# Grouped convolution and a 2048 x 2048 linear layer with LoRA on eight cores: the last eight row blocks as Strassen products in pairs

## The diff under test

Blocks 8 to 15 are taken as four pairs. A pair is a 2 x 2 matrix of quarters (two row blocks, two halves of k) times a 2 x 2 matrix of quarters of h (two halves of k, 64 of the 128 columns of each sample), and is computed by seven products (Strassen in Winograd's form) in place of eight: each is 8 k-steps of three matmuls over 256 columns. VectorE makes four sums of quarters of h once (`make_t`) and four sums of weight quarters for each pair (`add_halves`); ScalarE and VectorE split these in float16 parts. Products that follow each other add up in one PSUM region; ScalarE copies intermediate states out (`copy_out`), and VectorE adds what is left (`join`). The LoRA product of blocks 0 to 13 is scaled by ScalarE into a buffer and added to the stored output by an accumulating DMA from GpSimd; blocks 14 and 15 keep the addition on VectorE. The x tiles get a slot each, which then hold h for the sums, so that loads of x wait for no slot. The diff, cut to its core:

```diff
--- before.py
+++ after.py
@@ sizes and numbering @@
-XF = 10
+XF = NP
-WS = 6
+WS = 12
+NB = 8
+NPAIR = (NOB - NB) // 2
+HC = P // 2
+LT = 3
-    + [(b, ALL) for b in range(NSPLIT, NOB - 1)] + [(NOB - 1, LOW), (NOB - 1, HIGH)]
+    + [(b, ALL) for b in range(NSPLIT, NB)]
+A11, S1, S2, S4, S3, A12, A22 = range(7)
+NPROD = 7
+T1, T2, T3, T4 = range(4)
-        W16 = sb("W16", [P, WS, 2, KB * P], F16)
+        W16 = sb("W16", [P, WS, 2, HKB * P], F16)
+        def region(j, k):
+
+            return quadrant({S1: C[:, 3, :], S4: C[:, 3, :], A12: Z}.get(k, Y[(NU + j) % 2]))
...
@@ SyncE: store(b) @@
                 sp.wait_ge(y_free, LAST[b] + 1)
-                sp.wait_ge(l_free, b + 1)
+                if b in ADDED:
+                    sp.wait_ge(l_added, b - ADDED[0] + 1)
...
@@ GpSimd @@
+            def store_lora(b):
+
+                pool.wait_ge(l_free, b + 1)
+                pool.wait_ge(stored[b % NX], 16 * (b // NX + 1))
+                nc.gpsimd.dma_start(out[rows(b), :], lt[:, b % LT * COL:(b % LT + 1) * COL], accum_op=ALU.add).then_inc(lora_in[b % LT], 16)
...
@@ ScalarE @@
+            def high_t2(i):
+
+                act.wait_ge(t_made, NT if i else 1)
+                if i:
+                    act.wait_ge(tt_lo, i)
+                nc.scalar.copy(t_half(i, 0), h_quarter(T_MADE[i])).then_inc(tt_hi, 1)
+
+            def copy_out(j, k):
+
+                act.wait_ge(p_done, NPROD * j + k + 1)
...
+                nc.scalar.copy(cx[:, i, :, c:c + HC], region(j, k)).then_inc(copied, 1)
+
+            def leave_lora(b):
+                act.wait_ge(z_ready, 2)
+                act.wait_ge(l_done, b + 1)
+                if b >= LT:
+                    act.wait_ge(lora_in[b % LT], 16 * (b // LT))
+                for t in range(NT):
+                    ins = nc.scalar.activation(lt[:, b % LT * COL + t * P:b % LT * COL + (t + 1) * P], C[:, b % 3, t * P:(t + 1) * P],
+                                               ACT.Copy, scale=linv[:, t:t + 1])
+                ins.then_inc(l_free, 1)
@@ ScalarE's order behind high_w(7, 1) @@
+            high_t2(T2)
             exp_logits()
+            high_p(0, A11)
+            high_t2(T3)
+            high_p(0, S1)
+            high_p(0, S2)
+            high_t2(T4)
             copy_zT()
+            high_p(0, S4)
+            high_p(0, S3)
+            sum_w(10)
+            high_p(0, A12)
+            high_p(0, A22)
+            sum_w(11)
+            for b in range(3):
+                leave_lora(b)
...
@@ VectorE @@
+            def add_halves(j, k):
+
+                b, c = pair_of(j)
+                if k == S1:
+                    dve.wait_ge(in_W[c % RAW], 16 * (c // RAW + 1))
+                    nc.vector.tensor_tensor(sumY, raw_half(c, 0), raw_half(c, 1), ALU.add).then_inc(s_made, 1)
...
+            def make_t(i):
+
+                q = [h_quarter(k) for k in range(4)]
+                if i == T1:
+                    nc.vector.tensor_tensor(q[0], q[0], q[2], ALU.subtract).then_inc(t_made, 1)
...
+            def low_t2(i):
+                dve.wait_ge(tt_hi, i + 1)
+                nc.vector.tensor_tensor(t_half(i, 1), h_quarter(T_MADE[i]), t_half(i, 0), ALU.subtract).then_inc(tt_lo, 1)
+
+            def join(j, k):
+
+                i, c = {S4: (0, HC), S3: (1, HC), A12: (0, 0)}[k]
+                dve.wait_ge(p_done, NPROD * j + k + 1)
+                dve.wait_ge(copied, 4 * j + {S4: 3, S3: 2, A12: 1}[k])
+                part_ = cx[:, i, :, c:c + HC]
+                nc.vector.tensor_tensor(part_, region(j, k), part_, ALU.add).then_inc(joined, 1)
@@ VectorE's order behind leave(6) @@
+            make_t(T1)
+            make_t(T3)
             low_w(6, 1)
+            make_t(T2)
+            make_t(T4)
+            leave(7)
             low_w(7, 0)
-            low_w(7, 1)
-            spread_w(9)
-            leave(7)
+            low_t2(T1)
             leave(8)
+            spread_w(8)
             logits()
             softmax()
+            low_w(7, 1)
+            low_t2(T2)
+            scale_w(8)
             leave(9)
+            low_p(0, A11)
+            low_t2(T3)
             scale_z()
+            add_halves(0, S1)
+            add_halves(0, S2)
+            low_p(0, S1)
             leave(10)
-            scale_w(8)
-            add_lora(0)
-            add_lora(1)
-            add_lora(2)
-            low_w(8, 0)
-            low_w(8, 1)
+            add_halves(0, S4)
+            add_halves(0, S3)
+            low_p(0, S2)
+            low_t2(T4)
+            low_p(0, S4)
+            low_p(0, S3)
+            low_p(0, A12)
+            low_p(0, A22)
+            spread_w(10)
             leave(11)
...
@@ TensorE @@
+            def product(j, k):
+
+                no = half_no(j, k)
+                pe.wait_ge(w_lo, no + 1)
...
+                o = region(j, k)
+                first = k in (A11, S1, A12)
+                for r in range(R):
...
+                    w0, w1 = (w16(no, i)[:, r * P:(r + 1) * P] for i in range(2))
+                    nc.tensor.matmul(o, w0, high, start=first and r == 0, stop=False, skip_group_check=not first)
+                    nc.tensor.matmul(o, w1, high, start=False, stop=False, skip_group_check=not first)
+                    mp = nc.tensor.matmul(o, w0, low, start=False, stop=r == R - 1, skip_group_check=not first)
+                mp.then_inc(p_done, 1)
@@ TensorE's order behind unit_part(10, 1) @@
             bound("z")
             unit_part(10, 2)
             turn()
             unit_part(11, 0)
-            bound("w8")
             first_loras()
             unit_part(11, 1)
             unit_part(11, 2)
-            for l in LORA_AFTER[NSPLIT + 1]:
+            for l in range(3, 6):
                 lora(l)
...
+            for l in range(6, NB):
+                lora(l)
+            for j in range(NPAIR):
+                for k in range(NPROD):
+                    product(j, k)
+                    if k == A11 and 0 < j < NPAIR - 1:
+                        bound(PAIRS[j + 1])
+                    if j and k in (A11, S1):
+                        lora(pair_of(j - 1)[k])
+                    if j == NPAIR - 1 and k in (S2, S4):
+                        lora(ADDED[k - S2])
```

More of the change, by code:

```diff
@@ L44 @@
 CAP = 2.0 ** 54
[L46 removed]
+XF = NP
 XH = 4
[L48 removed]
 RAW = 4
[L50 removed]
+WS = 12
 NX = 8
 NSPLIT = 5
+NB = 8
+NPAIR = (NOB - NB) // 2
+HC = P // 2
+QC = NT * HC
+LT = 3
 LOW, HIGH, ALL = (0, 2), (2, 4), (0, 4)
 UNITS = [(b, LOW) for b in range(NSPLIT)] + [(b, HIGH) for b in range(NSPLIT)] \
[L57 removed]
+    + [(b, ALL) for b in range(NSPLIT, NB)]
 NU = len(UNITS)
 LAST = {b: u for u, (b, ts) in enumerate(UNITS)}
+LAST.update({b: NU + b - NB for b in range(NB, NOB)})
+A11, S1, S2, S4, S3, A12, A22 = range(7)
+NPROD = 7
+T1, T2, T3, T4 = range(4)
 STEPS = [(0, 1), (1, 2), (2, 4), (4, 6), (6, 8), (8, 10), (10, 12), (12, 14), (14, 16)]
@@ L156, in adaln_ffn @@
         dull = sb("dull", [P, 2], F32)
-        Bsel = sb("Bsel", [3 * ZR, O], F32)
+        wide = sb("wide", [P, O], F32)
+        xflat = xf[:, :, :].rearrange("p n w -> p (n w)")
+        condb, ctxb, ctxs = cx[:, 0], cx[:, 1], cx[:, 0]
+        Bsel = wide[0:3 * ZR, :]
+        sumY, sumZ = wide[:, 0:HKB * P], wide[:, HKB * P:2 * HKB * P]
+        sumV = T16[:, :, :, :].rearrange("p a g w -> p (a g w)").bitcast(F32)[:, 0:HKB * P]
+        lt = T32[:, :, :].rearrange("p g w -> p (g w)")
         Y = [ctx.enter_context(nc.psum_tensor(f"Y{i}", [P, COL], F32)) for i in range(2)]
@@ L225, in adaln_ffn @@
         sm_exp = sem("sm_exp")
+        t_made = sem("t_made")
+        tt_hi = sem("tt_hi")
+        tt_lo = sem("tt_lo")
+        s_made = sem("s_made")
+        p_done = sem("p_done")
+        copied = sem("copied")
+        joined = sem("joined")
+        lora_in = [sem(f"lora_in{s}") for s in range(LT)]
+        l_added = sem("l_added")
         z_ready = sem("z_ready")
@@ L245, in h_staged @@
             a, b = STEPS[s]
-            return hs[:, a % HS * 512:(a % HS + b - a) * 512].rearrange("p (r c) -> p r c", c=64)
+            first = a // 2 * 4 * XW + a % 2 * R * 64
+            return xflat[:, first:first + (b - a) * R * 64].rearrange("p (r c) -> p r c", c=64)
         def h_part(part_, s):
@@ L257, in sums_of @@
             bank_ = Z if B_BANK[key] == "Z" else E_
-            return bank_[:, COL - NBOUND + first:COL - NBOUND + first + n]
+            return bank_[:, COL - NBOUND + first:COL - NBOUND + first + (1 if key in PAIRS else n)]
         def xcol(s):
             return s if s < 3 else 2 + STEPS[s][0] // 4
[L263 to L269, removed]
         def rows(b):
@@ L294, in adaln_ffn @@
         X_AT = {k: i + 1 for i, k in enumerate([k for k in TAKEN if k[0] in "xs"])}
-        A_AT = {k: i + 1 for i, k in enumerate(SUMS + [f"w{b}" for b in range(NSPLIT + 5, NOB)])}
+        A_AT = {k: i + 1 for i, k in enumerate(SUMS)}
         B_BANK = {k: "EZ"[i % 2] if i < BEFORE_Z else "E" for i, k in enumerate(SUMMED)}
```

(237 more changed lines are left out.)

151 lines of the change are left out of this document (93 added, 58 removed).

## What the kernel has to compute

```python
conv = lax.conv_general_dilated(x, weight, (1,), [(4, 4)], feature_group_count=4)   # x 32 x 128 x 2048, 9 taps
h = conv + einsum('nd,od->no', c, c_weight)[:, :, None] + bias[None, :, None]
y = einsum('bth,oh->bto', h, W_base) + b_base                                       # W_base 2048 x 2048
z = einsum('bth,erh->bter', h, lora_A[active])                                      # 4 experts, rank 8
alpha = softmax(log(domain_prior[active] + 1e-12) + router logits)
out = x + y + einsum('bteo,bte->bto', einsum('bter,eor->bteo', z, lora_B[active]) * 2.0, alpha)
```

## The kernel as it stood

| | |
|---|---|
| median of 3 runs | 228.26 us (227.69 to 228.43) |
| the profiled execution: its own span, slowest core | 227.3 us (cores 223.9 to 227.3) |
| granted TensorE clock, all cores | 0.999 to 1.000 |
| TensorE matmul busy | 214.3 us, 94% |
| VectorE busy | 141.0 us, 62% |
| ScalarE busy | 111.6 us, 49% |
| GpSimd busy | 12.2 us, 5% |
| chain that ended last | PE 79%, DVE 10%, issue 4%, DMA 3%, ACT 2% |
| HBM read, written | 27.36 MB, 4.19 MB |

### Profiler output for the unedited kernel

The page is one execution under the profiler, slowest core; times in us unless marked ns, Lnnn a source line. Parts: engine busy times, 40 slices in busy tenths (PEclk is TensorE's granted clock), DMA queues, the critical chain, the costliest instruction groups (busy, mean ns, idle before and its releaser), DMA issues.

```text
span 227.3 us, 4119 instructions; the slowest of 8 cores (223.9 to 227.3 us)
## 1 busy us (share of the span) xinstructions
PE 214.3 (94%) x1603; PEld 144.0 (63%) x1603; DVE 141.0 (62%) x393; ACT 111.6 (49%) x132; POOL 12.2 (5%) x25
## 2 busy tenths in 40 slices
PE   1797999988999999999999999899999999999994
PEld 1685899877989889996444444344444444444683
DVE  6479998959999799534139586652548055721311
ACT  2558889959999996300017170753096028000000
POOL 4000002770000000000000000000000000000000
PEclk9999999999999999999999999999999999999999
DMA  6968999867566102960002575496651010101010
GB/s 132 298 224 236 278 320 280 252 199 209 197 223 233 47 3 82 297 226 0 0 3 65 167 169 200 97 264 197 230 183 50 0 49 0 46 3 46 12 61 23
DMA packets 9476, 31.83 MB, mean 140 GB/s; under 512 B 1360, under 2 KB 1872, under 8 KB 7312
## 3 DMA queue, kind: packets, MB, share of 16 engines
q1 hardware_dynamic: 9216, 30.47, 43.1%
q0 software_dynamic: 240, 1.09, 1.8%
HBM read 27.36 MB, written 4.19 MB: 139 GB/s over the span
## 4 chain that ended last, share of the span: by engine, by line
PE 79%; DVE 10%; issue 4%; DMA 3%; ACT 2%; another core or an unknown queue 1%; SPq 1%; DVEq 0%; ACTq 0%
PE Y L1138 23%; PE Y L1119 22%; PE Y L1123 22%; PE C L1042 6%; DMA T<-tconv 3%; PE C L1058 2%; DVE W L721 2%; ACT junk L459 1%; DVE xh L683 1%; PE C L1148 1%; DVE hs L693 1%; DVE xres L751 1%; PE Z L1093 1%; DVE xres L737 1%
## 5 line engine op out<-in xcount | busy, mean ns | idle before, releaser
L1119 PE MATMUL Y<-h,W 128*128 128x256 f16 (+1 forms) x352 | 104.9, 321 | 0.8 <-issue 0.8
L1123 PE MATMUL Y<-h,W 128*128 128x256 f16 (+1 forms) x352 | 104.8, 320 | 0.0
L1138 PE MATMUL Y<-h,W 128*128 128x256 f16 (+1 forms) x352 | 59.1, 321 | 0.0
L497 ACT ACTIVATE W<-raw,ws 128x1024 f16<-128x1024 f32 x32 | 35.5, 1138 | 37.8 <-DVE ws L638 37.7
L737 DVE SCALAR_TENSOR_TENSOR xres<-Y,yinv,xres 128x128 f32<-128x128 f32 x64 | 18.6, 345 | 51.7 <-PE Y L1138 51.4
L1119 PEld LDWEIGHTS Y<-h,W 128*128 128x128 f16 x352 | 34.3, 97 | 21.7 <-issue 1.2
L1138 PEld LDWEIGHTS Y<-h,W 128*128 128x128 f16 x352 | 34.1, 98 | 20.9
L1123 PEld LDWEIGHTS Y<-h,W 128*128 128x128 f16 x352 | 34.3, 98 | 20.1
L721 DVE SCALAR_TENSOR_TENSOR W<-raw,ws,W 128x1024 f16<-128x1024 f32 x32 | 40.0, 1278 | 3.9 <-ACT W L497 3.8
L459 ACT ACTIVATE junk<-raw 128x2048 bf16<-128x2048 f32 x16 | 30.4, 1898 | 8.2 <-DMA raw<-wt 8.1
L1042 PE MATMUL C<-T,xh 128*128 128x256 f16 (+1 forms) x336 | 29.5, 246 | 1.7 <-DVE xh L683 1.2
(11 more groups left out here) (128 smaller groups left out, 121.5 us busy)
## 6 DMA issues: line engine op xcount, KB each, us to landing
raw<-wt SPq DMA_DIRECT2D x16, 1024.0 KB, 8.4
xres<-xr SPq DMA_DIRECT2D x16, 256.0 KB, 5.7
out<-xres SPq DMA_DIRECT2D x15, 256.0 KB, 3.2
xf<-xc SPq DMA_DIRECT2D x7, 516.0 KB, 9.1
T<-tconv SPq DMA_DIRECT2D x2, 384.0 KB, 7.1
xf<-xc SPq DMA_DIRECT2D x2, 258.0 KB, 5.9
out<-xres SPq DMA_DIRECT2D x2, 128.0 KB, 1.7
cw_sb<-cw SPq DMA_DIRECT2D x1, 144.0 KB, 2.3
```

The source lines that it names most:

```text
L497: nc.scalar.activation(w_half(W16[:, b % WS, 0, :], half), w_half(raw[:, b % RAW, :], half), ACT.Copy, scale=ws[:, b:b + 1]).then_inc(w_hi, 1)
L1119: nc.tensor.matmul(o, w0, hh, start=kb == 0, stop=False)
L1123: nc.tensor.matmul(o, w1, hh, start=False, stop=False)
L1138: my = nc.tensor.matmul(o, W16[:, b % WS, 0, kb * P:(kb + 1) * P], hl, start=False, stop=kb == KB - 1)
```

## Timing with the edit

The kernel now needs 3.2% more time.

The changed kernel takes 235.44 us, the median of four runs (234.46 to 236.66), where the kernel before takes 228.06 us; the ratio is 1.0322, with a 95% interval of 1.0271 to 1.0373. It is 7.4 us slower. In some executions of any of these kernels the cores of one die or both run some per cent longer at a lower clock; times, medians and ratios here leave those out and compare with the kernel before on the same chip. The profiled execution took 236.66 us, and the span of its slowest core, core 5, is 234.8 us.

What follows compares the result with a forecast made beforehand. TensorE was taken as the limit, gapless at full clock: 228.3 - 9.6 saved + 11 lost ahead of the products + 1.5 for stalls and last output = 231.2, lowered to 230.4 us for overlapping waits; range 224.5 to 234.5.

Steps and rivals of the forecast that it cites:

- Four pairs give back 9.6 us: TensorE, last eight blocks: two blocks take 18.3 us as seven products instead of 20.7, saving 9.6 us over four pairs.
- VectorE as the price ahead of the products: VectorE before the first pair: eight wide passes, about 19 us, for activation sums and splits; z some 6 us later.
- Three waits there of 4, 3 and 4 us: TensorE held at the transposes 4 us, by zT's later copy 3, at LoRA products 3 to 5 4; together about 11.
- Afterwards: During the pairs: VectorE needs some 18.5 us a pair against TensorE's 18.7; 1 us added for stalls.
- Tail, 0.5 us: End of the kernel: 0.5 us added for the narrower last output.
- The strongest way to the other side: Stretch ahead of the products: only 4 us of holds, then gapless products, giving 225 us; faster overall had chance 0.27.

## Review

### Why the prediction missed the size

The direction was right and the size was not: 230.4 us was forecast with a range of 224.5 to 234.5, and 235.44 was measured. The main cause of the loss is TensorE waiting for work in ScalarE's and VectorE's in-order programs, and most of what the forecast left out is one wait: product S2 of the first pair waits for ScalarE to copy product A11 out, and that copy stands behind the sum over block 12, whose load was late, and behind two LoRA evacuations that wait for accumulating DMAs. With only those two evacuations moved behind the copies the kernel took 229.9 instead of 235.4 us. With the copies also ahead of the sum, z scaled and zT copied earlier, LoRA products 3 to 7 issued later and the sum over block 12 behind the third copy, and every pass, product and DMA kept, it took 221.2 us, against 228.1 before, some 3% less.

The sum on the spans of the slowest cores, 227.3 us before and 234.8 after:

| | us |
|---|---|
| span before | 227.3 |
| last eight blocks: from 138.6 to 224.3 before, from 146.07 to 231.1 after without the wait and the half clock below | -10.3 |
| first product later, 146.07 instead of 138.6: waits of 2.5, 2.4 and 3.0, and 0.7 in the steps around them, less 1.1 that this core was ahead | +7.5 |
| wait before S2 of the first pair | +6.8 |
| half clock behind that wait (S2 5.3 us instead of 2.8, and 0.3 of S4) | +2.8 |
| tail behind the last matmul, 3.7 instead of 3.0 | +0.7 |
| span after | 234.8 |

The rows that the second line rests on, of core 3 before (first matmul of block 8, last sixteen of block 15) and of core 5 after (last matmul of the last product):

```profile
138.61 0.38 PE L1119 MATMUL Y<-h,W 128*128 128x512 f16 x1
...
222.38 1.91 PE L1138 MATMUL Y<-h,W 128*128 128x256 f16 x16
```

```profile
230.84 0.27 PE L1459 MATMUL Y<-xf,W 128*128 128x256 f16 x1
```

Point by point:

- "Four pairs give back 9.6 us", from matmul steps of 0.109 and 0.216 us: right. The steps are the same in the changed kernel, and the stretch is 10.3 us shorter when its wait and its half clock are taken out, 0.7 of it a wait for a bound that the kernel before had there. The Trainium skill, in "TensorE: Matmul & The Clock Gate", Part 1, puts the step of N columns at full clock at N divided by 2.4 GHz and some 2.5 ns, by which I estimate 109 and 216 ns; the traces agree.
- VectorE as the price ahead of the products, 2.4 us for each wide pass and z 6 us late: right in kind, too large for z. A pass took 2.28 us, and z's bounds were taken at 115.7 instead of 112.4 us: 3.3 us later, or 4.4 with the 1.1 us by which this core was ahead.
- Three waits there of 4, 3 and 4 us, 11 together: right in place and too large. They measured 2.5, 2.4 and 3.0 us on the slowest core, 7.9 together. When scaling z, copying zT and issuing the LoRA products were moved, they went but for 0.65 us.
- "Afterwards" 1 us of stalls, because VectorE has 18.5 us of work in a pair of 18.7: this step failed. The first pair alone cost 6.8 us of waiting there on the slowest core. The forecast weighed one engine's amount of work over whole pairs and did not follow ScalarE's program into the first one. From the second pair on the reckoning holds: pairs of 18.8 us without a gap. In the first pair TensorE waited 1.5 to 6.8 us before one product, and since the slowest of eight cores is measured, the longest wait counts.
- Left out altogether: the clock. The forecast priced each wait at its own length. In the changed kernel the granted clock falls to half, 1.2 in place of 2.4 GHz, within the wait before S2 and stays there until S4 has begun, which cost 2.8 us more on the slowest core. With the copies of A11 and S1 moved ahead of the sum over block 12 and only the three early waits left, the two slowest cores, at 227.7 and 228.5 us, had a mean clock of 0.978, and the other six, at 223.9 to 225.8 us, had 0.992. The Trainium skill, in "TensorE: Matmul & The Clock Gate", Part 1, says that the half rate is the default state and that activity releases it; the rows agree as far as they go, since the kernel before, without such waits, ran at 0.999 or more, and the profiled execution of the order without them (221.2 us) at 0.998 or more.
- Tail, 0.5 us: right, 0.7 measured.
- The strongest way to the other side, 225 us if the products ran gapless behind only 4 us of waits, did not come about in the changed kernel, which had 7.9 us of waits ahead of the products and 6.8 among them. With the orders changed as above both conditions nearly hold, and the time was 221.2 us.

The two waits missed have one form. An instruction that depends on a DMA was placed ahead of one that TensorE needs at once. In the changed kernel it was first the evacuation of LoRA products 6 and 7, which needs one of three buffers back from an accumulating DMA; with that and the three early waits removed, the sum over block 12 did it, on four of eight cores, with a wait of up to 7.1 us for the load, and held the kernel at 227.2 us until it was moved as well.

### What to carry to other kernels

When a change makes TensorE's next product depend on another engine's copy, walk that engine's program backwards from the copy and price every wait in it that ends with a DMA, at the longest landing of the busiest window, not the median. A budget of busy time for each pair says whether the steady part fits; it says nothing of the first pair, where the programs of two stages interleave. A saving in matmul columns can be real and still be lost twice, as waiting and as clock, and here reordering without removing any work turned a time 3.2% longer (235.4 us) into one some 3% shorter (221.2 against 228.1 us).

### What the runs showed of the hardware

- An accumulating DMA of 256 KB from GpSimd lands 3.8 us after its issue at best, 5.2 in the median and 12.6 at the longest on the slowest core of the changed kernel (a plain store of the same size: 3.6 in the median). The long ones were in flight with the 1 MB loads of blocks 12 and 13, at a DMA share of 0.97 from 148.5 to 158 us. With LoRA products 6 and 7 emptied later the longest was 7.6 us on the slowest core and up to 12.8 on the others, so the long landings stayed; ScalarE no longer waited for them ahead of the copies. The Trainium skill, in "DMA: Bandwidth & Descriptors", Queues, rings and completion order, says that a DMA engine takes packets from its queues in turn, by which a transfer's landing would depend on what else is queued; the rows agree as far as they go, and no run isolated it.
- Around waits of TensorE of 1 to 3 us each, a few of them within 20 us, the granted clock was half on some cores for 3.4 to 10 us and full on others of the same execution: with products 6 and 7 emptied later, cores 1 and 3 had the three waits and a mean clock of 0.999; core 6 had them too (the second of 0.9 instead of 2.4 us), a mean clock of 0.978, and ended 2.9 to 3.6 us later. What decides between the two is not shown.
- All eight cores ran float16 matmuls (TensorE 94% busy on the slowest core) at a mean granted clock of 0.999 to 1.000 for the 224 to 227 us of the kernel before.
